# Token-stationary projection, row products behind the Fourier ones, eight low halves, regrouped second layers

### What does this kernel compute?

```python
# per core: x is (512, 128), T = 4 tiles of 128 tokens
xn = layernorm(layernorm(x)) * ln_w + ln_b
a  = sigmoid(log_gamma) * tanh(xn @ Wa.T + Wa_b)      # 32 states
u  = xn @ WB.T + WB_b
a_hat = fft(a); mag = maximum(abs(a_hat), 1e-8)
a_hat = a_hat * sigmoid(2 * (1 - mag))
h_hat = scan over tokens of h = a_hat * h + fft(u)
y  = real(ifft(h_hat)) @ WC.T + WC_b + D_skip * layernorm(x)
x1 = x + layernorm(y)
t  = rms(layernorm(x1)) * norm_scale                  # 8 experts, top 2, hidden 256
h_e = glu * sigmoid(1.702 * glu) * (lin + 1)          # [glu, lin] = clipped t @ w1[e] + b1[e]
moe = sum_e w_e * (h_e @ w2[e] + b2[e])
out = x1 + layernorm(layernorm(x1) + moe)
```

### What was edited?

- The projection's product has a tile of tokens as its stationary operand and both weight matrices (64 columns) as the moving one, one PSUM bank for each pair. VectorE scales each tile's result out of PSUM by the tokens' 1/std; eight products with the identity turn a and u into the layout of four groups. The diagonal matrices, the product with ones and the copy au are gone, and tanh and the shift of u read PSUM.
- The products of beta move behind the projection; the wait for third_s and the two DCOL row products move behind the Fourier products and MIXW; the copy dcol stands ahead of the product that writes S, which becomes two. PE waits for the gate before the first low half.
- SyncE waits for both X transfers before it issues the weight loads.
- All eight w1_lo halves come by way of PE and ScalarE; before, VectorE formed the last two during the experts.
- The state products go by state half, not by tile. The warming runs are 6, 4 and 5 products instead of 5, 2 and 4.
- The second pair's transpose stands ahead of the third first half instead of behind it, and the first hidden pass on VectorE behind it.
- Second layers: experts 1 and 2 both follow first layer 4, 3 follows 5, 4 follows 6, 5 follows 7. Those of experts 6 and 7 and their additions go by token pairs, and each expert-6 pair has a PSUM bank of its own. The last tile's addition and statistics stand ahead of the first pair's finish.

```diff
-        XT, PAU, FOLD, RB, BETA, DCOL, MIXW, ZT = (0, 1), 2, 3, 4, 6, 1, 0, 1
-        AHAT, UHAT, Y = (5, 7), 6, (4, 5, 6, 7)
-        LOW = (2, 3)
+        XT, PAU, FOLD, AU, BETA, DCOL, MIXW, ZT = (0, 1), (2, 3), 3, (4, 5), 6, 4, 0, 1
+        AHAT, UHAT, Y = (7, 1), 6, (4, 5, 6, 7)
+        LOW = (3, 2)
         Z1T, MISC, Y2 = (0, 6), 7, (6, 7)
         LAST = (0, 1, 2, 3)
         RING = (2, 3, 4, 5, 0, 1)
         SPLIT = 3
-        FORMED = 6
-        WARM = (5, 2, 4)
+        WARM = (6, 4, 5)
+        ROUTED = 3
+        SECONDS = {3: (0,), 4: (1, 2), 5: (3,), 6: (4,), 7: (5,)}
...
                 sp.dma_start(X[:, tiles(i), :], x[pair_cols(i), :].rearrange(by_tile, p=P)).then_inc(x_in[i], 16)
+            for i in range(PAIRS):
+                sp.wait_ge(x_in[i], 16)
             for e in range(NE // 2):
                 sp.dma_start(w1_s[:, 2 * e:2 * e + 2, :], w1[:, 2 * e:2 * e + 2, :]).then_inc(w1_in[e], 16)
...
-            act.wait_ge(proj_done, 1)
-            act.activation(au[:], bank[:, PAU, 0:2 * P].rearrange("p (k t) -> p k t", k=2),
-                           ACT.Identity).then_inc(au_done, 1)
-            act.wait_ge(scaled_done, 1)
+            act.wait_ge(turned_done, 1)
             act.wait_ge(beta_done, 1)
-            act.activation(aT[:].rearrange("p (l c) -> p c l", l=L), scaled[:, 0, :].rearrange("p (c l) -> p c l", l=L), ACT.Tanh, bias=beta[:, 0:1]).then_inc(a_done, 1)
+            act.activation(aT[:].rearrange("p (l c) -> p c l", l=L),
+                           bank[:, AU[0], 0:P].rearrange("p (c l) -> p c l", l=L), ACT.Tanh,
+                           bias=beta[:, 0:1]).then_inc(a_done, 1)
...
+            w1_low(1)
             act.wait_ge(zT_ready, 1)
             act.wait_ge(dcol_done, 1)
             act.activation(skipT[:], bank[:, ZT, :], ACT.Identity, bias=dcol[:, 1:2],
                            scale=dcol[:, 0:1]).then_inc(skip_done, 1)
-            w1_low(1)
             w1_high(3)
+            w1_low(2)
+            w1_high(4)
+            w1_low(3)
+            w1_high(5)
             act.activation(warm[:], two[:], ACT.Silu)
-            w1_low(2)
-            w1_low(3)
-            w1_high(4)
-            w1_high(5)
             w1_low(4)
             w1_high(6)
+            w1_low(5)
             w1_high(7)
-            w1_low(5)
+            w1_low(6)
+            w1_low(7)
...
-                if i == 0:
-                    dve.wait_ge(beta_ready, 1)
-                    dve.tensor_tensor(beta[:], bank[:, BETA, 0:2], bab, ALU.add).then_inc(beta_done, 1)
-            for i in range(PAIRS):
+            def scale_proj(i):
                 dve.wait_ge(rs_done[0], i + 1)
+                dve.wait_ge(proj_done, i + 1)
                 for j in pair(i):
-                    dve.tensor_scalar(diag[:, j, :], ident, rs[:, 0, 1, j:j + 1], None,
-                                      ALU.mult).then_inc(diag_done, 1)
+                    dve.tensor_scalar(scaled[:, j, :, :].rearrange("p k n -> p (k n)"),
+                                      bank[:, PAU[i], j * 2 * NS:(j + 1) * 2 * NS], rs[:, 0, 1, j:j + 1], None,
+                                      ALU.mult).then_inc(scaled_done, 1)
+            scale_proj(0)
             dve.tensor_scalar(var[:, 0, 0, :], mv[:, 0, :, 1], EPS, None, ALU.add).then_inc(plain_done[0], 1)
             dve.tensor_scalar(nmean[:, 0, :], mv[:, 0, :, 0], -1.0, None, ALU.mult).then_inc(nmean_done, 1)
+            scale_proj(1)
+            dve.wait_ge(beta_ready, 1)
+            dve.tensor_tensor(beta[:], bank[:, BETA, 0:2], bab, ALU.add).then_inc(beta_done, 1)
             loose(dve.tensor_scalar(var[:, 1, 0, :], var[:, 0, 1, :], 1.0 + EPS, None, ALU.add))
-            dve.wait_ge(au_done, 1)
-            dve.wait_ge(rb_done, 1)
-            dve.tensor_tensor(scaled[:, 0, :], au[:, 0, :], bank[:, RB, 0:P], ALU.mult).then_inc(scaled_done, 1)
-            link(dve.tensor_tensor(scaled[:, 1, :], au[:, 1, :], bank[:, RB, 0:P], ALU.mult))
+            dve.wait_ge(turned_done, 2)
             dve.wait_ge(beta_done, 1)
             dve.tensor_scalar(uT[:].rearrange("p (l c) -> p c l", l=L),
-                              scaled[:, 1, :].rearrange("p (c l) -> p c l", l=L), beta[:, 1:2], None,
+                              bank[:, AU[1], 0:P].rearrange("p (c l) -> p c l", l=L), beta[:, 1:2], None,
                               ALU.add).then_inc(u_done, 1)
-            dve.wait_ge(dcol_ready, 1)
-            dve.tensor_copy(dcol[:], bank[:, DCOL, 0:2]).then_inc(dcol_done, 1)
             dve.wait_ge(sq_done, 2)
...
             for r in range(2):
                 loose(dve.tensor_copy(ahat[:, r, :], bank[:, AHAT[r], 0:P]))
             loose(dve.tensor_scalar(ahat[:, 2, :], bank[:, AHAT[1], 0:P], -1.0, None, ALU.mult))
+            dve.wait_ge(dcol_ready, 1)
+            dve.tensor_copy(dcol[:], bank[:, DCOL, 0:2]).then_inc(dcol_done, 1)
             settle()
             dve.wait_ge(gate_done, 1)
-            link(dve.tensor_tensor(S[:, 2:5, :, :].rearrange("p r l c -> p r (l c)"), ahat[:],
-                                   gate[:].rearrange("p (o m) -> p o m", o=1).to_broadcast([P, 3, P]), ALU.mult))
+            for pieces in (slice(0, 2), slice(2, L)):
+                c = slice(pieces.start * C, pieces.stop * C)
+                n = c.stop - c.start
+                loose(dve.tensor_tensor(S[:, 2:5, pieces, :].rearrange("p r l c -> p r (l c)"), ahat[:, :, c],
+                                        gate[:, c].rearrange("p (o m) -> p o m", o=1).to_broadcast([P, 3, n]),
+                                        ALU.mult))
+            settle(chain[0] - 1)
...
-            hid_half(0, 0)
...
-            def low_late(e):
-                dve.wait_ge(w1_round, e + 1)
-                dve.tensor_tensor(w1_lo[:, e, :], w1_s[:, e, :], w1_hi[:, e, :].bitcast(F32),
-                                  ALU.subtract).then_inc(lo_late, 1)
...
+            add_expert(NE - 2, pair(0), NE - 1)
             for j in pair(0):
                 add_last(j)
             sum_stats(pair(0))
+            add_expert(NE - 2, pair(1), NE)
             add_last(2)
             sum_stats(range(2, 3))
+            add_last(3)
+            sum_stats(range(3, 4))
             dve.wait_ge(x1_done, TT)
             for j in pair(0):
                 finish(j, 1)
-            add_last(3)
-            sum_stats(range(3, 4))
...
+            pe.wait_ge(wabw_done, 1)
+            pe.wait_ge(centre_done, 1)
+            pe.matmul(bank[:, FOLD, 0:2 * NS], centre[:], wabw[:], start=True, stop=True).then_inc(fold_done, 1)
+            turn_x(1)
+            pe.wait_ge(wabc_done, 1)
+            for i in range(PAIRS):
+                pe.wait_ge(xT_done, i + 1)
+                for j in pair(i):
+                    last = pe.matmul(bank[:, PAU[i], j * 2 * NS:(j + 1) * 2 * NS], xT[:, tile_cols(j)],
+                                     wabc[:].rearrange("p k n -> p (k n)"), start=True, stop=True)
+                last.then_inc(proj_done, 1)
             for k in range(2):
                 for q in range(TT):
                     last = pe.matmul(bank[quad(q), BETA, k:k + 1], wab[:, k, :], ln_b, start=True, stop=True)
             last.then_inc(beta_ready, 1)
-            pe.wait_ge(wabw_done, 1)
-            pe.wait_ge(centre_done, 1)
-            pe.matmul(bank[:, FOLD, 0:2 * NS], centre[:], wabw[:], start=True, stop=True).then_inc(fold_done, 1)
-            turn_x(1)
-            pe.wait_ge(wabc_done, 1)
-            for i in range(PAIRS):
-                pe.wait_ge(xT_done, i + 1)
-                for k in range(2):
-                    for q in pair(i):
-                        last = pe.matmul(bank[quad(q), PAU, k * P:(k + 1) * P], wabc[:, k, :], xT[:, tile_cols(q)],
-                                         start=True, stop=True)
-            last.then_inc(proj_done, 1)
-            pe.wait_ge(ones_set, 1)
-            for q in range(TT):
-                pe.wait_ge(diag_done, q + 1)
-                last = pe.matmul(bank[quad(q), RB, 0:P], ones[:], diag[:, q, :], start=True, stop=True)
-            last.then_inc(rb_done, 1)
-            pe.wait_ge(third_in, 16)
-            for r in range(2):
-                last = pe.matmul(bank[:, DCOL, r:r + 1], rows[0:1, r, :], ident[0:1, 0:1], start=True, stop=True)
-            last.then_inc(dcol_ready, 1)
+            for k in range(2):
+                for q in range(TT):
+                    pe.wait_ge(scaled_done, q + 1)
+                    last = pe.matmul(bank[quad(q), AU[k], 0:P], scaled[:, q, k, :], ident, start=True, stop=True)
+                last.then_inc(turned_done, 1)
             pe.wait_ge(a_done, 1)
...
             for r in range(2):
                 last = pe.matmul(bank[:, UHAT, r * P:(r + 1) * P], dft[:, r, :], uT[:], start=True, stop=True)
             last.then_inc(uhat_done, 1)
+            pe.wait_ge(third_in, 16)
             for r in range(2):
```

(129 more changed lines are left out.)

### Where does the old version spend its time?

The page is one execution under the profiler, slowest core; times in us unless marked ns, Lnnn a source line. Parts: engine busy times, 40 slices in busy tenths (PEclk is TensorE's granted clock), DMA queues, the critical chain, the costliest instruction groups (busy, mean ns, idle before and its releaser), DMA issues.

```text
span 83.8 us, 1287 instructions; the slowest of 8 cores (79.9 to 83.8 us)
## 1 busy us (share of the span) xinstructions
PE 64.9 (77%) x410; PEld 50.1 (60%) x410; DVE 57.9 (69%) x241; ACT 45.9 (55%) x93; POOL 12.0 (14%) x27
## 2 busy tenths in 40 slices
PE   4897029539697299799799999999999999889000
PEld 1265029424461254388599887698898989798000
DVE  1285201389998867598499999979385675959970
ACT  0844902999977306649986992391919284000510
POOL 5147110000000023311064000000000000000540
PEclk9999999999999965999999999999999999999985
DMA  0949999710000000000000000000000000000022
GB/s 20 236 112 190 309 315 375 298 60 0 4 8 0 0 0 0 0 0 4 0 0 8 4 0 0 0 0 0 0 0 0 8 0 0 0 0 0 0 63 63
DMA packets 2326, 4.35 MB, mean 52 GB/s; under 512 B 240, under 2 KB 1552, under 8 KB 2192
## 3 DMA queue, kind: packets, MB, share of 16 engines
q1 hardware_dynamic: 1744, 3.62, 14.6%
q10 hardware_dynamic: 576, 0.65, 2.9%
HBM read 4.01 MB, written 0.26 MB: 51 GB/s over the span
## 4 chain that ended last, share of the span: by engine, by line
PE 50%; DVE 22%; DMA 12%; ACT 7%; issue 4%; ACTq 1%; POOLq 1%; POOL 1%; DVEq 0%
DMA third_s<-in_third 12%; PE bank L1024 11%; PE bank L991 9%; PE bank L994 9%; PE bank L992 8%; PE bank L945 4%; DVE acc L813 3%; ACT glu L485 2%; ACT lin L486 2%; ACT L429 2%; PE bank L928 1%; PE bank L1062 1%; DVE q L629 1%; PE bank L921 1%; PE bank L962 1%
## 5 line engine op out<-in xcount | busy, mean ns | idle before, releaser
L485 ACT ACTIVATE glu<-bank,b1g 128x256 f32<-128x256 f32 (+1 forms) x22 | 12.0, 588 | 10.9 <-PE bank L994 10.9
L991 PE MATMUL bank<-tT_hi,w_hi 128*128 128x256 f32 (+1 forms) x44 | 15.3, 348 | 1.2 <-DVE tT_hi L759 0.6
L1024 PE MATMUL bank<-w_s,lin 128*128 128x128 f32 x128 | 15.3, 275 | 0.6 <-DVE acc L813 0.6
L1024 PEld LDWEIGHTS bank<-w_s,lin 128*128 128x128 f32 x128 | 15.1, 192 | 1.2 <-issue 0.7
L994 PE MATMUL bank<-tT_lo,w_hi 128*128 128x256 f32 (+1 forms) x44 | 14.8, 336 | 0.0
L992 PE MATMUL bank<-tT_hi,w_lo 128*128 128x256 f32 (+1 forms) x44 | 14.5, 330 | 0.0
L356 POOL TENSOR_TENSOR rs<-var,half 128x2 f32<-128x2 f32 (+1 forms) x9 | 6.2, 690 | 57.3 <-DVE var L857 33.2
L486 ACT ACTIVATE lin<-bank,b1l 128x256 f32<-128x256 f32 (+1 forms) x22 | 12.1, 592 | 0.0
L749 DVE SCALAR_TENSOR_TENSOR lin<-glu,lin 128x512 f32<-128x512 f32 (+1 forms) x12 | 10.4, 870 | 0.4
L991 PEld LDWEIGHTS bank<-tT_hi,w_hi 128*128 128x128 f32 x44 | 8.3, 188 | 3.2 <-issue 1.0
L813 DVE SCALAR_TENSOR_TENSOR acc<-bank,wts,acc 128x128 f32<-128x128 f32 x32 | 9.0, 343 | 1.2 <-PE bank L1024 1.2
(11 more groups left out here) (159 smaller groups left out, 92.5 us busy)
## 6 DMA issues: line engine op xcount, KB each, us to landing
w_s<-in_w SPq DMA_DIRECT2D x4, 512.0 KB, 11.4
w_s<-in_w SPq DMA_DIRECT2D x1, 1024.0 KB, 15.1
third_s<-in_third ACTq DMA_DIRECT2D x1, 348.0 KB, 10.2
X<-in_x SPq DMA_DIRECT2D x2, 128.0 KB, 3.1
second_s<-in_second ACTq DMA_DIRECT2D x1, 128.0 KB, 3.2
out<-fin SPq DMA_DIRECT2D x1, 128.0 KB, 1.9
first_s<-in_first ACTq DMA_DIRECT2D x1, 99.0 KB, 2.8
b_blocks<-in_b SPq DMA_DIRECT2D x4, 4.0 KB
```

The lines of the kernel that those rows point to most:

```text
L485: return act.activation(dst, src, ACT.Silu, bias=b1g[:, e, h:h + 1], scale=ALPHA)
L991: pe.matmul(dst, w1_hi[:, e, c], tT_hi[:, t], start=True, stop=False)
L1024: last = pe.matmul(to, lin[:, e, h, tile_cols(j)], w2_s[:, e, h * D:(h + 1) * D], start=(h == 0), stop=(h == HB - 1))
```

### How fast was the old version?

| | |
|---|---|
| median of 3 runs | 86.09 us (85.92 to 86.1) |
| profiled execution | 85.62 us |
| its span, slowest core | 83.8 us (cores 79.9 to 83.8) |
| PE busy | 64.9 us (77%) |
| VectorE busy | 57.9 us (69%) |
| ScalarE busy | 45.9 us (55%) |
| granted PE clock, mean per core | 0.910 to 0.991 |
| chain that ended last, share | PE 50%, DVE 22%, DMA 12%, ACT 7% |

### What was expected?

The prediction took a chain of latencies, not a busy engine, to bound the kernel where the change acts first. Gains of 3.8, 0.2, 0.2, 0.7 and 0.4 us summed to 5.3 us, giving 80.8 us, range 79.3 to 82.6.

### Did it help?

Run time went down by 4.4%.

The kernel after takes 82.31 us (median of 4 runs, 81.84 to 82.4), the kernel before 86.03 us beside it (4 runs). The ratio is 0.956, 95% interval 0.952 to 0.960: 3.7 us faster. The profiled execution took 82.33 us; the span of its slowest core, core 0, is 80.5 us (cores 77.7 to 80.5).

What follows compares the result with a forecast made beforehand.

Steps and rivals of the forecast that it cites:

- Main cause: Ahead of the Fourier products: PE waits behind two DCOL row products for third_s; squares start near 10.0 instead of 13.76, 3.8 us.
- The new projection: Ahead of tanh: dropping the copy au, the row-sum product and its multiplication brings tanh 0.4 us earlier, within the 3.8 us.
- The split of the product that writes S: At the S product (0.56 us), ahead of the scan: splitting it gives 0.2 us.
- The step that failed: From S through the scan, back-to-back VectorE work: whatever is gained ahead of it arrives whole at the state products.
- the way to the other side: Late weights make ScalarE's rounding and PE's low halves hold the state products, taking back all 5 us; about 87 us; slower 0.04.
- the order by state half: After the scan: state products of one state half ahead of the other give 0.2 us.
- Second pair's transpose: Among the first halves: the transpose hides behind the third half instead of leaving PE idle 0.58 us; gains 0.7 us.
- tail: After the last hidden pass: four fewer accumulations follow, one more second layer stands ahead; net 0.4 us.
- stalls on tT_lo: At the second pair's transpose: some stalls while it hides behind the third half, allowed for in its 0.7 us.

### Why was the prediction right, and where it failed?

The prediction was 80.8 us, in a range of 79.3 to 82.6; the kernel went from 86.03 to 82.31 us. The direction, the range and the main mechanism were right, and one step failed: the claim that whatever is gained ahead of the scan arrives whole at the state products. That the time still fell within the range is in part luck: two gains that were counted too small or not at all, 1.1 us together (below), offset half of what this step cost. Without them the kernel would have come out near 83.4 us, an estimate.

**Main cause, as predicted.** Before, PE could not start the Fourier products until third_s, a transfer of constants, had landed at 12 us, 3.1 us after the tanh (aT) was written, because two small products that need it stood ahead in PE's list; so it was on the slow half of the cores. In the kernel after S, the scaled result of these products from which the scan starts, begins at 13.86 us on the slowest core instead of 16.95. The change removes this wait twice. With the two products moved behind the Fourier ones alone, the kernel before took 83.46 us instead of 86.53. With the weight loads held until x had landed alone, third_s landed before it was needed, and the kernel took 82.63 us. Taking that hold out of the kernel after left its time as it was (82.14 us), though S started up to 2.2 us later: PE was the later of the two there, for the reason below. From issue to landing third_s took 10.2 us with the weights issued beside it and 5.1 us with the hold. The Trainium skill says in "DMA: Bandwidth & Descriptors", under "Queues, rings and completion order", that a transfer engine goes round between the queues that have work, a packet at a time; by that rule weights on another queue slow third_s while both are under way, and the two durations agree.

**The size of that term.** 3.8 us were expected, 3.1 came. The new projection was to bring tanh forward by 0.4 us. On core 0 of the kernel after, the slowest, the second half of X landed only at 5.4 us and the projection's products took 1.81 us instead of 1.10 (core 7), so tanh began at 9.05 us; on cores 3 to 6 it began at 7.5 to 7.8 and S at 12.3 to 12.6. The new projection was not run alone. The kernel before with the weights held has the old one: there tanh began 3.4 us after the second half of X on core 0 and at 8.3 to 8.5 us on cores 3 to 5, where X came early. So the new one brings up to 0.9 us where X comes early and nothing on the slowest core (3.6 us from X to tanh). The split of the product that writes S, taken for 0.2 us, brought under 0.1: the first step of the scan starts 0.54 us behind S instead of 0.59.

**The step that failed.** From S to the state products the kernel after takes 14.1 us instead of 11.9. VectorE has H, the result of the scan, as early behind S as before (11.4 us in both), but PE, in order, still has low halves (the products that form the rests w1_lo of the weights) and warming products (which only keep it busy) to do, and begins the state products 2.7 us after H instead of 0.44. The earlier scan is not the reason: with either repair alone in the kernel before, S started at 12.9 to 14.8 us instead of 17 on the slow cores, and the state products still followed it by 11.9 us on every core, with PE waiting for H. What the prediction put at nothing is the work that the same change adds to PE's list there. It puts six low halves ahead of the state products instead of four, at 1.2 us each at full rate, and four warming products instead of two, 0.4 us: 2.8 us by the timelines, an estimate, where PE had 0.6 to 2.1 us of idle time ahead of the state products in the kernel before. With the old plan of the low halves put back (two of them behind the state products, the last two on VectorE) the kernel took 80.63 us, 1.7 us less, and PE waited for H again on every core. The clock adds the rest. PE idles ahead of the first low half (3.25 us on core 3), after which the granted clock is 0.50, 1.2 GHz, from 14 to 18 us: the two identity products of a low half take 2.04 us there instead of 1.10. Six warming products ahead of it kept them at 1.12 to 1.13 us on six cores, where the state products came 0.8 us after H, and the kernel took 81.47 us. The kernel before had this low rate on six cores as well, and its state products still came 11.9 us after S: only with the longer list does it cost time. The prediction had named this wait for PE as the way to the other side, but through late weights; the weights were not late, the list of PE was long, and it took back 2.2 us, not all 5.

**State products and clock behind them.** Expected: 0.2 us from the order by state half. Measured: 5.25 us from the state products to tT_hi, the input of the experts, instead of 5.46 on cores at full clock, so 0.2; the new order was not run alone. On the two slowest cores of before the stretch took 6.15 and 6.16 us: PE had idled 2.1 us ahead of it and ran at a granted clock of 0.50 from 30 to 32 us on core 3. On the other six, with 0.6 to 1.4 us of idle time, it took 5.46. The kernel after, with PE busy up to the state products, does not show the fall on any core, another 0.7 us that the prediction did not count. It is the other face of the long list: with the old plan of the low halves the fall came back on one core, the one with 2.1 us of idle time.

**Second pair's transpose and tail.** Expected 0.7 and 0.4 us, measured 1.1 and 0.4, both on the slowest cores. With the transpose put back alone the kernel took 83.13 us, which by itself is not clear of the noise, but the stretch from tT_hi to the end took 48.4 us instead of 47.3, and PE's idle time of 0.58 us ahead of the second pair's first product returned. From the start of the two transposes to that of PE's next product it is 0.96 us there and 0.29 us in the kernel after; the prediction had charged stalls on tT_lo that did not come. At the end, twelve additions follow the last hidden pass (VectorE's last operation on an expert's hidden values) instead of sixteen, and one more second layer (1.8 us of PE) stands ahead of it, as forecast. The tail was not run alone; its 0.4 us is what the transpose leaves of the stretch.

Sum by stretches, slowest core against slowest core: -3.1 + 2.2 - 0.9 - 1.5 = -3.3 us of span. The sum forecast was -5.3.

### What carries over to other kernels?

Work hidden under a chain of latencies has room only as long as the chain: when more is moved under it, add up the list of the hiding engine as well, at the clock that it will have after its idle time. Feeding the chain earlier used none of that room here, as the hidden work moved with it; the two added low halves and two added warming products did. Two repairs of one wait do not add; try each alone: here the new order alone gave 3.1 us, the held weights alone 3.9 us, and the whole change, with its other parts, 3.7 us. And where an engine has become the later of two, work can be moved off it at once: the old plan of the low halves inside the new kernel took 80.63 us, the lowest time of all kernels run, though its ratio, 0.924 to 0.940, overlaps with that of the six warming products, 0.930 to 0.952.

### What did the hardware show?

- Two cores of the same profile can run the same stretch at different rates: in the kernel after the first two identity products took 1.10 us on core 5 and 2.04 us on core 3. The granted clock shows it there (0.50 on core 3 from 14 us on), but not everywhere: on core 0 they took 2.05 us at a printed clock of 1.00. The duration of a known product is the surer sign.
- The Trainium skill, in "TensorE: Matmul & The Clock Gate", section "What's actually happening", says that the array runs at one of two clocks and that activity releases the faster one. The traces agree: the falls shown above are to 0.50, with PE idle ahead of them, and warming products were followed by the full rate on six cores of eight.
- An equal idle time does not settle it: ahead of the first low half of the kernel after PE idled 3.25 us on cores 3 and 5 alike, and only on core 3 did that low half run at half rate (on core 5 the clock fell later, to 0.63 from 14 to 16 us and 0.52 from 16 to 18).
